# A recommendation tower on one core: the first groups' operands picked by TensorE, later pair products, their first operand copied to PSUM

## The chip, the cores and the metric

The kernel runs on one core of a Trainium2 chip. The metric is the time of one execution on the device in microseconds; smaller is better. A core has five engines with queues of their own: TensorE (PE in the profile, its weight loads PEld), VectorE (DVE), ScalarE (ACT), GpSimd (POOL) and SyncE (SP), which here only issues DMAs. They wait for one another through semaphores alone.

## The reference

For each of 512 samples 40 embedding rows of 16 floats are gathered, three layers of pairwise interactions follow, and an MLP. Cut to what matters:

```python
e = jnp.stack([tbl_f[ids[:, f]] for f in range(40)], axis=1)   # [512, 40, 16]
x = e
for k in (k0, k1, k2):                  # k0 [128,40,40], k1 and k2 [128,128,40]
    x = jnp.einsum('bhd,bmd,ohm->bod', x, e, k)
    outputs.append(jnp.sum(x, axis=-1))
h = jnp.concatenate([*outputs, dense_ctx], axis=1)
h = jnp.maximum(h @ W_top1 + b_top1, 0.0)
h = jnp.maximum(h @ W_top2 + b_top2, 0.0)
return h @ W_top3
```

All of it is in float32. The first `x` is `e` itself, so layer 1 is symmetric in its two factors.

## The kernel before

The 512 samples are worked in 16 groups `g` of 32; a group's columns are 32 samples x 16 = 512, one PSUM buffer (2 KB a partition). Every engine runs a program of its own, and the order of work inside a group is fixed by tables of bank numbers: a group has 40 banks `q`, and each engine does its side work of the next group after the bank that a table names.

**Gathering.** GpSimd fetches the embedding rows by eleven indirect DMAs a group (`gather`, L616) into `rows_in`. SyncE scatters them into `x0_t` (feature on the partition, L188), replicates that to 128 partitions (L195), and from it loads shifted views: `second` for t = 0 to 6 (L204, four buffers) and `first` (L211, three DMAs, one buffer).

**Layer 1.** VectorE multiplies `second` by `first` (`product`, L449, seven for a group, after the banks of `PROD_Q`), and TensorE multiplies each product by its part of `k0` (`pair_matmul`, L272, after the banks of `PAIR_Q`), adding up in `ps_x1`. ScalarE rounds the sum to `x1_hi` (L524), VectorE takes the rest, `x1_lo` (L453), and a sum for the MLP (`z0_sum`, L458).

**Layer 2.** In bank `q` TensorE multiplies 128 columns of `x1` by 4 features' worth of `k1`, in three matmuls of high and low parts (L287 to L289), into one of five buffers `ps_y`. VectorE or ScalarE then takes the bank out (`OWNER`: 18 banks V, 22 banks S in a group). VectorE multiplies by the sample's `x0_g` and adds (L428, four instructions a bank). ScalarE scales (L505): the first two of a tile go to `sums`, the others to `scaled`, and GpSimd adds those (L641), 14 a group. Between its first adds GpSimd issues the gathers of group g+2, two after each. A tile is ten banks; after a tile VectorE reduces its sums to `x2_k` (`reduce_x2`, L437, which waits for the tile's last GpSimd add) at banks 6, 16, 26 and 36. TensorE multiplies `x2_k` by a block-diagonal `blocks` (the gram matmul, L298, after the banks of `GRAM`: 0, 10, 20 and 30), and ScalarE copies the result into `gram`.

**Layer 3 and the MLP** run for the first half of the samples between the banks of groups 8 and 9, and for the second half at the end.

**The start.** SyncE and ScalarE load indices and weights. ScalarE rounds `k1` to `k1_hi` (L570), VectorE takes `k1_lo` in one instruction (L469), TensorE warms up with 12 matmuls (L367), and group 0's products and pair matmuls run ahead of its first bank. The weights of the later layers (`k2` and seven more) stand in SyncE's queue after group 1's `first`.

In the profile a digit inside a name is left out: `x_hi` is `x1_hi`, `ps_y` any of the five buffers, `k_lo` is `k1_lo`.

Of the kernel before, what the change touches and what calls it, by code (L numbers as in the profile page):

```python
# [6 lines left out]
P = 128  # L7
GB = 32
# [45 lines left out]
X0B_Q = [9 if g == TURN + 1 else 5 for g in range(G)]  # L54
# [4 lines left out]
LAYER3_Q, LAYER3_STEPS = 13, 27  # L59
MLP1_Q, MLP2_Q, MLP3_Q = ((3, 6), (13, 16)), (22, 24), 30  # L60
# [16 lines left out]
def build(nc, ids, base, table, dense_t, k0a, k0b, k1, k2, w1, w1d, b1, w2, b2, w3, ident_in, mask_in, out):  # L77
    with ExitStack() as ctx:
# [42 lines left out]
        k1_stage = gram[:].rearrange("h m b -> h (m b)")[:, 0:M * H]  # L121
        pairs_b = scaled[:].rearrange("p a c -> p (a c)")[0:ROWS, 0:NPAIR * H]
# [57 lines left out]
        def _(sp):  # L180
            def scatter(g):
                sp.wait_ge(gathered[g % 2], 16 * TG * (g // 2 + 1))
                if g >= 2:
                    sp.wait_ge(x0g_full, g - 1)
                    sp.wait_ge(prod_ready, (g - 1) * NPAIR)
# [48 lines left out]
            scatter(0)
            replicate(0)
            load_second(0, 0)
            load_first(0)
            for t in range(1, NPAIR):
# [6 lines left out]
            load_first(1)
            for dst, src in ((k2_sb, k2), (w1_sb, w1), (w1d_sb, w1d), (w2_sb, w2), (w3_sb, w3), (b1_sb, b1),
                             (b2_sb, b2), (dense_sb, dense_t)):
                sp.dma_start(dst[:], src).then_inc(late_in, 16)
# [17 lines left out]
        def _(pe):  # L266
            def pair_matmul(L, t):
# [33 lines left out]
            def x0_blocks(g, grams):  # L301
                pe.wait_ge(x0m_in, 16 * SH * (g + 1))
# [34 lines left out]
            def mlp1(h, o):  # L337
# [5 lines left out]
                mlp1_begin(h, o, dst)  # L343
# [352 lines left out]
```

## Time and profile before

| | |
|---|---|
| median of 3 runs | 741.25 us (738.47 to 741.58) |
| profiled execution | 740.05 us, of which the span of instructions is 738.1 us |
| TensorE busy | 672.4 us, 91% of the span |
| VectorE busy | 579.4 us, 78% |
| GpSimd busy | 486.3 us, 66% |
| ScalarE busy | 437.0 us, 59% |
| DMA moved | 46.59 MB, mean 63 GB/s |

The first bank's first matmul starts 51.13 us into the span; the first banks of the groups after it start at 101.31, 139.91 and from there about every 38.5 us. Busy shares are means over the whole span, and the waits of an engine matter only where the work that ends last waits with it. So the reading goes by stage: the start, group 0, the regular groups, the two groups with layer 3 and the MLP in them, and the tail.

### The profile page before, as it was taken

What the parts mean: (1) busy time and instruction counts of PE and PEld (TensorE: products, weight loads), DVE (VectorE), ACT (ScalarE), POOL (GpSimd) and SP (SyncE); (2) the same over time, 40 slices, a digit from 0 to 9 for tenths busy, and PEclk for the clock granted to TensorE, in tenths of its full rate; (3) what the DMA queues carried; (4) which work ended last, traced back from release to release, by engine and by line L of the source; (5) the groups of instructions that cost most, each with busy time, mean ns of one, the idle gap of its engine ahead of it and who ended that gap; (6) DMA issues with size and microseconds to landing.
All of it is one profiled execution on the core that took longest, in us unless ns stands there. A gap on an engine that the chain in (4) does not pass through costs nothing.

```text
span 738.1 us, 10207 instructions
## 1 busy us (share of the span) xinstructions
PE 672.4 (91%) x2612; PEld 482.8 (65%) x2612; DVE 579.4 (78%) x1364; ACT 437.0 (59%) x1524; POOL 486.3 (66%) x406
## 2 busy tenths in 40 slices
PE   0275899999999999999999999999999999999998
PEld 0233576767676767676677867776666666777776
DVE  1243698799999999899997566797999989889810
ACT  3013476757576767767673554676767675768801
POOL 5815668686878777777777356477777778455600
PEclk9988999999999999999999999999999999999989
DMA  6147321323122221313131211211313131300000
GB/s 200 23 115 264 91 83 36 81 50 83 48 75 56 52 79 33 97 18 111 21 97 26 76 43 13 77 49 30 98 19 111 21 96 25 105 19 1 1 1 0
DMA packets 58169, 46.59 MB, mean 63 GB/s; under 512 B 37910, under 2 KB 40560, under 8 KB 57856
## 3 DMA queue, kind: packets, MB, share of 16 engines
q1 hardware_dynamic: 52066, 41.14, 20.1%
q0 software_dynamic: 5632, 1.33, 2.1%
q10 hardware_dynamic: 414, 3.48, 1.3%
q8 instruction: 21, 0.34, 0.2%
q14 instruction: 36, 0.29, 0.1%
HBM read 8.95 MB, written 0.00 MB: 12 GB/s over the span
## 4 chain that ended last, share of the span: by engine, by line
PE 41%; POOL 21%; DMA 11%; SPq 9%; DVE 8%; issue 7%; ACT 3%; DVEq 0%; POOLq 0%; ACTq 0%
POOL rows_in L616 13%; PE ps_y L287 9%; PE ps_y L288 9%; PE ps_y L289 8%; POOL sums L641 8%; PE ps_z L315 5%; PE ps_x L272 4%; SPq L204 3%; PE ps_tail L298 3%; DVE sums L428 3%; DVE x_k L437 2%; DVE prod L449 2%; DMA second<-x_t 2%; DMA x_t<-rows_in 2%; DMA rows_in<-table,idx 2%
## 5 line engine op out<-in xcount | busy, mean ns | idle before, releaser
L641 POOL TENSOR_TENSOR sums<-sums,scaled 128x512 f32<-128x512 f32 x224 | 289.0, 1293 | 167.4 <-ACT scaled L505 153.7
L428 DVE SCALAR_TENSOR_TENSOR sums<-ps_y,x_g,sums 128x128 f32<-128x128 f32 x1152 | 315.1, 339 | 46.8 <-PE ps_y L289 36.9
L287 PE MATMUL ps_y<-k_hi,x_hi 128*128 128x512 f32 x640 | 314.0, 491 | 1.5 <-DVE x_lo L453 1.5
L505 ACT ACTIVATE scaled<-ps_y,x_g 128x128 f32<-128x128 f32 x896 | 251.2, 392 | 87.9 <-PE ps_y L289 85.6
L288 PE MATMUL ps_y<-k_lo,x_hi 128*128 128x512 f32 x640 | 253.4, 396 | 0.0
L289 PE MATMUL ps_y<-k_hi,x_lo 128*128 128x512 f32 x640 | 253.1, 395 | 0.0
L505 ACT ACTIVATE sums<-ps_y,x_g 128x128 f32<-128x128 f32 x512 | 146.8, 373 | 135.0 <-PE ps_y L289 134.4
L616 POOL DMA_INDIRECT rows_in<-table,idx x176 | 196.4, 1116 | 43.0 <-issue 30.0
L449 DVE TENSOR_TENSOR prod<-second,first 120x512 f32<-120x512 f32 x112 | 133.5, 1192 | 52.2 <-DMA first<-x_t 44.2
L287 PEld LDWEIGHTS ps_y<-k_hi,x_hi 128*128 128x128 f32 x640 | 120.8, 189 | 57.8 <-DVE sums L428 16.1
L288 PEld LDWEIGHTS ps_y<-k_lo,x_hi 128*128 128x128 f32 x640 | 120.9, 189 | 47.5 <-issue 21.7
L289 PEld LDWEIGHTS ps_y<-k_hi,x_lo 128*128 128x128 f32 x640 | 120.7, 189 | 29.4
L437 DVE TENSOR_REDUCE x_k<-sums 128x128 f32<-128x1024 f32 x64 | 126.3, 1973 | 8.4 <-issue 4.4
L272 PE MATMUL ps_x<-prod,pairs 120*128 120x512 f32 x224 | 118.2, 614 | 11.8 <-DVE prod L449 11.8
L298 PE MATMUL ps_tail<-blocks,x_k 128*128 128x328 f32 x128 | 48.9, 464 | 15.9 <-DVE x_k L437 15.9
L272 PEld LDWEIGHTS ps_x<-prod,pairs 120*128 120x128 f32 x224 | 42.8, 195 | 27.2 <-issue 15.2
L315 PE MATMUL ps_z<-gram,k_sb 128*128 128x256 f32 x160 | 41.8, 398 | 0.7 <-ACT gram L534 0.6
L298 PEld LDWEIGHTS ps_tail<-blocks,x_k 128*128 128x128 f32 x128 | 21.5, 188 | 31.1 <-DVE x_k L437 28.0
L315 PEld LDWEIGHTS ps_z<-gram,k_sb 128*128 128x128 f32 x160 | 32.0, 201 | 9.8 <-issue 4.5
L308 PE MATMUL ps_tail<-ident,x_t 40*128 40x40 f32 x64 | 7.2, 239 | 32.3 <-DMA x_t<-rows_in 31.5
L534 ACT ACTIVATE gram<-ps_tail 128x328 f32<-128x328 f32 x64 | 29.6, 463 | 5.7 <-PE ps_tail L298 5.7
L308 PEld LDWEIGHTS ps_tail<-ident,x_t 40*128 40x128 f32 x64 | 5.3, 143 | 38.2 <-issue 38.2
(52 smaller groups left out, 115.1 us busy)
## 6 DMA issues: line engine op xcount, KB each, us to landing
second<-x_t SPq DMA_DIRECT2D x112, 240.0 KB, 3.5
first<-x_t SPq DMA_DIRECT2D x48, 80.0 KB
rows_in<-table,idx POOLq DMA_INDIRECT x176
gram<-k ACTq DMA_DIRECT2D x1, 2560.0 KB, 12.1
x_t<-x_t SPq DMA_DIRECT2D x32, 80.0 KB
k_sb<-k SPq DMA_DIRECT2D x1, 2560.0 KB
blocks<-x_g SPq DMA_DIRECT2D x128, 10.0 KB
x_t<-rows_in SPq DMA_DIRECT2D x32, 27.5 KB
```

The lines of the kernel that those rows point to most:

```text
L272: pe.matmul(ps_x1[:], pairs[:, t * H:(t + 1) * H], prod[:, t % PR, :], start=(t == 0), stop=(t == NPAIR - 1)).then_inc(pair_mm, 1)
L287: pe.matmul(y[:], hi, k1_hi[:, ks], start=True, stop=False)
L288: pe.matmul(y[:], hi, k1_lo[:, ks], start=False, stop=False)
L289: pe.matmul(y[:], lo, k1_hi[:, ks], start=False, stop=True).then_inc(full, 1)
L298: pe.matmul(ps_tail[:, 0:GW], x2_k[:, n % X2R, :], blocks[:, g % 2, k, :], start=True, stop=True).then_inc(gram_full, 1)
L315: ins = pe.matmul(ps_z[:, 0:HB], k2_sb[:, m * H:(m + 1) * H], gram[:, m, :], start=(m == 0), stop=(m == M - 1))
L428: dve.scalar_tensor_tensor(out=acc, in0=y, scalar=s, in1=acc, op0=ALU.mult, op1=ALU.add).then_inc(mac_done, 1)
L437: dve.tensor_reduce(x2_k[:, n % X2R, :], sums[:, n % NJ].rearrange("p s o -> p o s"), AX.X, ALU.add).then_inc(x2_ready, 1)
L449: dve.tensor_tensor(prod[:, t % PR, :], second[:, t % SLOTS, :], first[:], ALU.mult).then_inc(prod_ready, 1)
L505: ins = act.activation(dst[:, i * H:(i + 1) * H], ps_y[q % YR][:, i * H:(i + 1) * H], ACT.Copy, scale=x0_g[:, g % GR * DG + j, n * MB + i: ...
L616: pool.indirect_dma_start(rows_in[0:n, g % 2, t * D:(t + 1) * D], None, table, bass.IndirectOffsetOnAxis(ap=idx[0:n, c:c + 1], axis=0)).th ...
L641: pool.tensor_tensor(dst, dst, scaled[:, add % SR, :], ALU.add).then_inc(pool_added, 1)
```

## The change

Five things are changed.

1. *The first two groups' operands.* SyncE no longer scatters and replicates groups 0 and 1. A table of selectors (120x744, zeros and ones) is loaded, and TensorE picks: three f32 matmuls of `rows_in` with selectors give `x0_t` (into `ps_y[0]`), three more give `first` (into `ps_x1`), and nine more give `second` for t = 1 to 3. ScalarE copies `x0_t` and `first` to SBUF, and the first four products of group 0 read `ps_y`. Group 1's `x0_t` is picked after bank 4 of group 0. The warm-up has 9 matmuls for 12.
2. *`k1_lo`* is computed in ten pieces instead of one: VectorE first waits for group 0's gathers, does three pieces, then one after each product.
3. *Order in a group.* Products stand at banks 15 to 27 instead of 4 to 22, pair matmuls at 20 to 32 instead of 9 to 27, `x1_high`, `x1_low` and `z0_sum` at 34, 36 and 38 instead of 29, 31 and 33.
4. *`first` in PSUM.* For all groups but 0, 9 and 10, ScalarE copies `first` into `ps_z` after bank 12 (`first_out`), and products read that. SyncE issues `first` right after the first load of `second`.
5. *Late weights* are issued in SyncE's turn of group 1 instead of ahead of all turns; and in the MLP the dense part comes ahead of the `z0` part.

The core of the diff:

```diff
-WARM_UP = 12
-PROD_Q = (4, 7, 10, 13, 16, 19, 22)
-PAIR_Q = (9, 12, 15, 18, 21, 24, 27)
-X1_HIGH_Q, X1_LOW_Q, Z0_Q = 29, 31, 33
+WARM_UP = 9
+PICKED = 4
+PICK_Q = 4
+PROD_Q = (15, 17, 19, 21, 23, 25, 27)
+PAIR_Q = tuple(q + 5 for q in PROD_Q)
+FIRST_Q = 12
+X1_HIGH_Q, X1_LOW_Q, Z0_Q = 34, 36, 38
-X0B_Q = [9 if g == TURN + 1 else 5 for g in range(G)]
+X0B_Q = [9 if g in (0, TURN + 1) else 5 for g in range(G)]
+IN_SBUF = (0, TURN + 1, TURN + 2)
+IN_PSUM = tuple(L for L in range(G) if L not in IN_SBUF)
...
+            def pick(g, base, n, dst):
+                for j in range(SH):
+                    rows = -(-(GB - j) // SH)
+                    ins = pe.matmul(dst[0:n, :].rearrange("p (b d) -> p b d", d=D)[:, j::SH, :],
+                                    selectors[:, base[j]:base[j] + n],
+                                    rows_in[:, g % 2, 0:rows * D].rearrange("p (t d) -> p t d", d=D),
+                                    start=True, stop=True)
+                return ins
...
-            pe.wait_ge(small_in, 16 * 2)
-            x0_blocks(0, 0)
             pe.wait_ge(k1h_ready, 1)
             for _ in range(WARM_UP):
-                pe.matmul(ps_y[0][:], k1_hi[:, 0:H], k1_hi[:, 0:COLS], start=True, stop=True)
+                pe.matmul(ps_y[YR - 1][:], k1_hi[:, 0:H], k1_hi[:, 0:COLS], start=True, stop=True)
+            pe.wait_ge(selectors_in, 16)
+            pick_x0(0, ps_y[0])
+            pick(0, [SH * P + j * ROWS for j in range(SH)], ROWS, ps_x1).then_inc(first_picked, 1)
+            for t in range(1, PICKED):
+                pick(0, [j * P + t for j in range(SH)], ROWS, ps_y[t]).then_inc(second_picked, 1)
...
-                dve.tensor_tensor(prod[:, t % PR, :], second[:, t % SLOTS, :], first[:], ALU.mult).then_inc(prod_ready, 1)
+                src = second[:, t % SLOTS, :] if L or t >= PICKED else ps_y[t][0:ROWS, :]
+                dve.tensor_tensor(prod[:, t % PR, :], src, ps_z[0:ROWS, :] if L in IN_PSUM else first[:],
+                                  ALU.mult).then_inc(prod_ready, 1)
...
             dve.wait_ge(k1h_ready, 1)
-            dve.tensor_tensor(k1_lo[:], k1_stage, k1_hi[:].bitcast(F32), ALU.subtract).then_inc(k1l_ready, 1)
+            dve.wait_ge(gathered[0], 16 * TG)
+            for c in range(CHUNKS - NPAIR):
+                k1_low(c)
             for t in range(NPAIR):
                 product(0, t)
+                k1_low(CHUNKS - NPAIR + t)
...
+            def first_out(L):
+                act.wait_ge(first_in, 16 * SH * L)
+                act.wait_ge(prod_ready, L * NPAIR)
+                if L == 1:
+                    act.wait_ge(x0_copied, 2)
+                elif L == TURN + 3:
+                    act.wait_ge(y_ready, 1)
+                act.activation(ps_z[0:ROWS, :], first[:], ACT.Copy).then_inc(first_copied, 1)
```

How VectorE's rows move. Ahead of group 0's first bank (`k_lo` is the low part of `k1`, `prod` a product), the kernel before has:

```order
L466 COPY blocks<-mask 128x64
L469 TENSOR_TENSOR k_lo<-gram,k_hi 128x5120
L449 TENSOR_TENSOR prod<-second,first 120x512 x7
L453 TENSOR_TENSOR x_lo<-ps_x,x_hi 128x512
L458 TENSOR_REDUCE z_sb<-ps_x 128x32
```

and the changed kernel, of which the first product's rows are shown:

```order
L525 COPY blocks<-mask 128x64
L518 TENSOR_TENSOR k_lo<-gram,k_hi 128x512 x3
L503 TENSOR_TENSOR prod<-ps_y,first 120x512
L518 TENSOR_TENSOR k_lo<-gram,k_hi 128x512
L503 TENSOR_TENSOR prod<-ps_y,first 120x512
```

The one long instruction is cut into ten, and it now stands behind the gathers and between the products.

Inside group 0, VectorE's rows from its first bank on, with the products of group 1 among the multiply-adds (`sums<-ps_y,x_g,sums`, four for a bank) and the reductions of a tile (`x_k<-sums`). Before:

```order
L428 SCALAR_TENSOR_TENSOR sums<-ps_y,x_g,sums 128x128 x8
L449 TENSOR_TENSOR prod<-second,first 120x512
L428 SCALAR_TENSOR_TENSOR sums<-ps_y,x_g,sums 128x128 x8
L449 TENSOR_TENSOR prod<-second,first 120x512
L428 SCALAR_TENSOR_TENSOR sums<-ps_y,x_g,sums 128x128 x4
L449 TENSOR_TENSOR prod<-second,first 120x512
```

and now:

```order
L473 SCALAR_TENSOR_TENSOR sums<-ps_y,x_g,sums 128x128 x28
L503 TENSOR_TENSOR prod<-second,ps_z 120x512
L482 TENSOR_REDUCE x_k<-sums 128x128
L473 SCALAR_TENSOR_TENSOR sums<-ps_y,x_g,sums 128x128 x4
L503 TENSOR_TENSOR prod<-second,ps_z 120x512
L473 SCALAR_TENSOR_TENSOR sums<-ps_y,x_g,sums 128x128 x4
```

The first product has moved behind seven banks, the products follow one another with a single bank between, and each reads `ps_z`.

SyncE's queue, at the place where the late weights stood (`k_sb` to `dense_sb`), before:

```order
L204 DMA second<-x_t 120x512 x4
L211 DMA first<-x_t 40x512 x3
L248 DMA k_sb<-k 128x5120
L248 DMA w_sb<-w 128x1536
```

and now, one turn later:

```order
L228 DMA first<-x_t 40x512 x3
L219 DMA second<-x_t 120x512 x6
L240 DMA blocks<-x_g 16x4x40 x8
L267 DMA k_sb<-k 128x5120
L267 DMA w_sb<-w 128x1536
```

They have moved behind group 2's `second` and `blocks`, ahead of the scatter of group 3.

## Rows read from the trace of the kernel before

**Rows 1.** Busy time by stage: start, group 0, group 1, 2-7, 8-9, 10-14.
```profile
core 0: us, PE busy (x) PEld busy (x) DVE busy (x) ACT busy (x) POOL busy (x), PEclk, DMA share, GB/s
0.00:51.13 51.13, 14.13 (x30) 7.40 (x31) 14.73 (x13) 6.65 (x4) 28.29 (x28) 0.93 0.41 120
51.13:101.31 50.18, 39.42 (x143) 27.82 (x143) 29.59 (x78) 24.98 (x90) 25.61 (x23) 0.90 0.53 158
101.31:139.91 38.60, 37.06 (x147) 26.88 (x146) 34.37 (x85) 26.47 (x96) 30.27 (x26) 1.00 0.14 31
139.91:371.13 231.22, 225.24 (x877) 159.46 (x876) 219.48 (x511) 158.91 (x566) 181.23 (x151) 1.00 0.25 63
371.13:476.94 105.81, 104.47 (x426) 77.52 (x425) 73.13 (x172) 56.63 (x198) 60.23 (x51) 1.00 0.22 57
476.94:668.67 191.73, 186.75 (x731) 133.50 (x730) 177.06 (x426) 132.44 (x472) 139.45 (x115) 1.00 0.22 55
```

**Rows 2.** Timeline of the start: start us, us, engine, line, what, [idle before].
```profile
13.94 4.47 ACT L570 ACTIVATE k_hi<-gram 128x5120 fp32r<-128x5120 f32 x1 [10.41 <-DMA gram<-k]
...
18.45 5.49 DVE L469 TENSOR_TENSOR k_lo<-gram,k_hi 128x5120 fp32r<-128x5120 f32 x1 [3.80 <-ACT k_hi L570]
...
18.66 6.13 POOL L616 DMA_INDIRECT rows_in<-table,idx  x1 [0.30 <-issue]
...
32.03 4.75 PE L367 MATMUL ps_y<-k_hi 128*128 128x512 f32 x12
...
39.96 0.69 DVE L449 TENSOR_TENSOR prod<-second,first 120x512 f32<-120x512 f32 x1 [16.02 <-DMA first<-x_t]
...
49.67 0.60 ACT L524 ACTIVATE x_hi<-ps_x 128x512 fp32r<-128x512 f32 x1 [17.23 <-PE ps_x L272]
...
50.30 0.69 DVE L453 TENSOR_TENSOR x_lo<-ps_x,x_hi 128x512 fp32r<-128x512 f32 x1 [2.58 <-ACT x_hi L524]
...
51.13 0.47 PE L287 MATMUL ps_y<-k_hi,x_hi 128*128 128x512 f32 x1 [1.50 <-DVE x_lo L453]
```

**Rows 3.** The chain that ended last, two pieces: start us, us, what.
```profile
25.10 2.21 DMA rows_in<-table,idx
...
68.03 11.98 DMA second<-x_t
```

**Rows 4.** Timeline of TensorE in group 0.
```profile
66.73 2.04 PE L272 MATMUL ps_x<-prod,pairs 120*128 120x512 f32 x2 [7.78 <-DVE prod L449]
```

**Rows 5.** Timeline of group 4, whose first bank starts at 216.99: TensorE and VectorE.
```profile
223.09 1.23 DVE L449 TENSOR_TENSOR prod<-second,first 120x512 f32<-120x512 f32 x1 [1.41 <-DMA first<-x_t]
...
225.11 1.02 PE L272 MATMUL ps_x<-prod,pairs 120*128 120x512 f32 x2
...
226.21 0.39 PE L288 MATMUL ps_y<-k_lo,x_hi 128*128 128x512 f32 x1
...
226.44 0.40 PE L289 MATMUL ps_y<-k_hi,x_lo 128*128 128x512 f32 x1
...
227.26 0.82 PE L298 MATMUL ps_tail<-blocks,x_k 128*128 128x328 f32 x2 [0.43 <-DVE x_k L437]
...
229.80 2.34 DVE L449 TENSOR_TENSOR prod<-second,first 120x512 f32<-120x512 f32 x1
...
238.43 0.82 PE L298 MATMUL ps_tail<-blocks,x_k 128*128 128x328 f32 x2 [0.57 <-DVE x_k L437]
```

**Rows 6.** Timeline of group 1, from 101.31 to 139.91: GpSimd, VectorE and TensorE.
```profile
106.79 1.29 POOL L641 TENSOR_TENSOR sums<-sums,scaled 128x512 f32<-128x512 f32 x1 [1.62 <-ACT scaled L505]
...
109.56 0.98 POOL L616 DMA_INDIRECT rows_in<-table,idx  x1 [0.31 <-issue]
...
117.97 1.32 POOL L616 DMA_INDIRECT rows_in<-table,idx  x1 [0.31 <-issue]
...
130.97 1.92 DVE L437 TENSOR_REDUCE x_k<-sums 128x128 f32<-128x1024 f32 x1 [2.76 <-POOL sums L641]
...
132.95 0.82 PE L298 MATMUL ps_tail<-blocks,x_k 128*128 128x328 f32 x2 [1.54 <-DVE x_k L437]
```

More of the change, by code:

```diff
@@ L74, with build @@
 AX = mybir.AxisListType
-def build(nc, ids, base, table, dense_t, k0a, k0b, k1, k2, w1, w1d, b1, w2, b2, w3, ident_in, mask_in, out):
+def build(nc, ids, base, table, dense_t, k0a, k0b, k1, k2, w1, w1d, b1, w2, b2, w3, ident_in, mask_in, select_in, out):
     with ExitStack() as ctx:
@@ L231, in _ @@
             sp.dma_start(base_sb[:], base).then_inc(idx_in, 16)
+            sp.dma_start(selectors, select_in).then_inc(selectors_in, 16)
             for dst, src in ((ident, ident_in), (mask, mask_in)):
                 sp.dma_start(dst[:], src).then_inc(small_in, 16)
[L234 to L238, printed above, removed]
+            for t in range(PICKED, NPAIR):
                 load_second(0, t)
             lay_blocks(0)
-            scatter(1)
-            replicate(1)
-            for t in range(SLOTS):
+            load_second(1, 0)
+            load_first(1)
+            for t in range(1, SLOTS):
                 load_second(1, t)
[L245 to L248, printed above, removed]
             for g in range(G):
@@ L256, in _ @@
                     replicate(g + 2)
-                    for t in range(SLOTS):
+                    load_second(g + 2, 0)
+                    load_first(g + 2)
+                    for t in range(1, SLOTS):
                         load_second(g + 2, t)
-                    load_first(g + 2)
                 if g == TURN + 1:
@@ L266, in _, with pick_x0 @@
         def _(pe):
+            def pick(g, base, n, dst):
[6 more added lines that the diff above has]
+                return ins
+            def pick_x0(g, dst):
+                pe.wait_ge(gathered[g % 2], 16 * TG)
+                pick(g, [j * P for j in range(SH)], P, dst).then_inc(x0_picked, 1)
             def pair_matmul(L, t):
@@ L342, in mlp1 @@
                     pe.wait_ge(h1_ready, h * O1 + 2)
[L343 removed]
+                mlp1_dense(h, o, dst)
+                mlp1_z0(h, o, dst)
                 mlp1_z1(h, o, dst)
@@ L375, in _ @@
                     bank(g, q)
+                    if g == 0 and q == PICK_Q:
+                        pick_x0(1, ps_z)
                     if g + 1 < G and q in PAIR_Q:
@@ L402, in _ @@
                     pe.wait_ge(scaled_ready, G * NS)
-                mlp1_begin(1, o, ps_h1[o][:, 0:HB])
+                mlp1_dense(1, o, ps_h1[o][:, 0:HB])
+            for o in range(O1):
+                mlp1_z0(1, o, ps_h1[o][:, 0:HB])
             gram_block(NT - 1, G)
@@ L578, in _ @@
                         scale_bank(g, q)
+                    if g == 0 and q == PICK_Q + 1:
+                        x0_out(1, ps_z)
                     if g + 1 < G and q == X0B_Q[g] + 2:
@@ L585, in _ @@
                         x1_high(g + 1)
+                    if g + 1 in IN_PSUM and q == FIRST_Q:
+                        first_out(g + 1)
                     if g == TURN and q == LAYER3_Q:
@@ L665 @@
         lay_b.append(np.where(twice[:, None], np.zeros((), k0.dtype), k0[:, m, h].T))
+    select = np.zeros((SH, M, SELW), np.float32)
+    col, lane = np.arange(P), np.arange(ROWS)
+    for s in range(SH):
+        select[s, col % M, s * P + col] = 1
+        select[s, (lane - NPAIR * (lane // M)) % M, SH * P + s * ROWS + lane] = 1
     ids = np.zeros((G, TG * SH, M), np.int32)
```

87 lines of the change are left out of this document (66 added, 21 removed).

## The prediction, made before the changed kernel ran

> **What bounds the kernel now.** I read the busy times by stage first [rows 1]. Between 101 and 669 us TensorE is busy 96 to 99% of each stage, so time can come from three places: the 51.1 us ahead of the first bank, group 0 (50.2 us, where the seven groups after it take 38.6 and 231.2/6 = 38.5 each), and whatever TensorE still waits inside a regular group.
>
> The timeline of the start [rows 2] shows a chain without slack. VectorE computes the whole low part of `k1` in one instruction (18.45, 5.49 us). The tenth gather of group 0, issued by GpSimd at 18.66, lasts 6.13 us instead of 0.98 and ends as that instruction does. The last gather starts at 25.10 and lands 2.2 us later [rows 3]. Then come scatter, replication and the loads of `second` and `first`; the first product starts at 39.96 after 16.02 us of idle time. Seven products, seven pair matmuls, `x_hi` and `x_lo` lead to the first bank at 51.13.
>
> In group 0 the first product of group 1 reaches TensorE only at 66.73, after 7.78 us of waiting [rows 4]. SyncE has put the late weights (3.9 MB by their shapes) in its queue just ahead of three loads of `second`; the first of these, issued at 68.03, lands 11.98 us later [rows 3]. The granted clock of the two stages is 0.93 and 0.90, so part of the work also ran at the lower of the two levels (1.2 GHz) [rows 1].
>
> A regular group [rows 5] has two waits of TensorE, both ahead of a gram matmul: 0.43 and 0.57 us by the row, for a reduction of VectorE. It is late because the first product waits 1.41 us for `first`, and because products read two SBUF tiles while GpSimd works: one takes 2.34 us instead of 0.69. The steps of a bank are 0.23 us apart (226.21, 226.44), so bank 10 is through at 226.68, and the gram starts at 227.26: the real loss is 0.15 above the row's idle time, 0.6 and 0.7 us, 1.3 us a group.
>
> Group 1 [rows 6] shows the next limit. Its `first` came early, so both waits are absent, yet the group still takes 38.6 us: the reduction of tile 1 waits 2.76 us for GpSimd's seventh add, and the gram at bank 30 starts at 132.95 after 1.54 us of idle time. GpSimd fits eleven gathers between its first seven adds.
>
> **The change, stage by stage.**
>
> *Ahead of the first bank.* The table of selectors is 120x744x4 B = 0.36 MB beside some 3.5 MB of `k1`, `k0` and indices that arrive by 13.9 us, so I put `k1` 1.2 us later: `k_hi` runs from 15.1 to 19.6. VectorE now holds `k_lo` back until the gathers have landed, so the tenth gather takes 0.98 and the last starts at 18.66+0.98+0.30 = 19.9 and lands at 22.2. The warm-up of 9 matmuls, from 12 in 4.75 us, ends near 23.4; this is later than the landing and decides. A pick is three small f32 matmuls, 512 columns in all. The nearest row is a pair matmul, also 512 f32 columns, 0.86 us (225.11 to 226.21 is the pair and the bank's first matmul, less 0.23 for that one) [rows 5]. Three starts in place of one: between 0.86 and 2.6, I take 1.1. `x0_t` is then copied by 25.5 and `first` by 26.6 (two copies by ScalarE at 0.60 each, the row of `x_hi`). From there VectorE alternates a product (0.69) with a tenth of `k_lo` (5.49/10 = 0.55), some 1.15 a pair with the usual overlap: the seventh product ends at 26.7 + 6x1.15 + 0.69 = 34.3. The three products that still load `second` are issued at 25.5 and need it from 31: covered. One pair matmul (0.86 + 0.2), `x_hi` 0.60 and `x_lo` 0.69 with their handovers put the first bank at **36.8 instead of 51.1: -14.3**. Bounds: 34.5 if the picks cost 0.86 and the copies overlap better, 40 if they cost 2.
>
> *Group 0.* Group 1's picks stand after bank 4, 2.9+0.7 us in, at 40.4. Their eleven gathers follow the last of group 0 (19.9) at 1.29 us apiece, with an index addition between, so the last starts near 34.7, plus what VectorE takes from GpSimd: ten pieces of `k_lo` (5.5 us) and three products from SBUF (2.1). All of it would land them at 44.5, none of it at 36.9; I take a third, 39.4, so no wait. No wait of 7.8 us is left, the late weights are gone from this group, and the group runs like a regular one without two of its four gram matmuls and with a pick more: by the chain of the next part, first add 0.6 us earlier than in a regular group, **37.6 instead of 50.2: -12.6**. Bounds: 37 and 42 (late gathers).
>
> *Regular groups.* Products read `ps_z`, so just one input is in SBUF. `x_lo`, with one PSUM input, takes the same 0.69, so VectorE sheds the waits for `first` and the long products, and both gram waits at banks 10 and 20 disappear: worth 1.3 to 1.6 us if nothing followed. But GpSimd's chain follows [rows 6]. In group 1 the first add starts 5.5 us into the group, and the seventh ends just ahead of the reduction that waited for it, 29.5 us in. Gathers beside a product take 1.24 to 1.32, others 0.98. Without such collisions one add and two gathers take 1.29+0.17+0.98+0.31+0.98+0.02 = 3.75; five of these, the sixth add with the last gather (2.4) and the seventh add (1.3) end at 5.5+18.8+2.4+1.3 = 28.0. From there to the gram is 2.1 us (130.9 to 132.95), from the gram to the next group's first bank 139.91-132.95 = 6.96 in group 1, where no pair matmul was left. Now the pair of bank 32 stands there: +0.86. Sum 28.0+2.1+6.96+0.86 = **37.9 instead of 38.55**. The freed 1.3 us come back as about 1 us at bank 30. The later `x_lo` (bank 36, behind a reduction) ends at about 37.3 by the same rows, just inside. Groups 1 to 7: 265.4 for 269.8, **-4.4**. Groups 10 to 13 likewise and group 14, which gathers nothing and is bound by TensorE and `x_lo`, at 37.1: 188.7 for 191.7, **-3.0**.
>
> ScalarE's new copy (0.6) waits for `first` at bank 12, about 12.5 us into a group. `first` landed 6.1 us in before, and now goes out ahead of three loads of `second`; behind the copy stand banks 13 to 18, and TensorE is five buffers ahead at most. In group 2 it is tighter: the late weights now go out at about 100 in group 1, and if the queue drains as slowly as before (5 us of issues and 12 more until 80.0), the scatter for group 3 lands at about 117, when bank 5 of group 2 wants it, and `first` a microsecond after bank 12. I add nothing, and 5 us to the upper end.
>
> *Groups 8 and 9.* They are TensorE's own, with layer 3 and the first half's MLP between banks; their products keep SBUF. Pairs used to stand ahead of two waits (the gram copies that bank 13 of group 8 and bank 9 of group 9 want) and so were partly free; now they come later. I take 106.8 for 105.8, **+1.0**. The tail waits for the last reduction either way: 0.
>
> **Sum:** -14.3-12.6-4.4+1.0-3.0 = -33.3 us on a device time of 740.05 (span 738.1): 706.8. The median of the runs shown is 741.25, 1.2 above it, the runs 738.5 to 741.6; I say 707.
>
> **One rule weighed.** The 6.13 us gather inside a 5.49 us product of two SBUF tiles says that such an instruction keeps GpSimd from issuing a gather. The Trainium skill (SBUF — State Buffer, Who interferes with whom) says that a VectorE instruction with two SBUF inputs contends with GpSimd instructions that read SBUF, and adds, as inferred, that writing DMA descriptors is not hindered by it. By that the gathers would gain nothing from products out of PSUM. The row speaks against the inferred half, and it enters as a rival.
>
> **Rivals.**
> - *As above* (55%): 699 to 713.
> - *The gathers don't get shorter* (10%): the seventh add ends at 29.4, a group takes 1.4 more, 39.3. Eleven groups and group 0: **723**. For it: no product out of PSUM has run beside a gather here. Against it: the multiply-adds, which read one PSUM and one SBUF tile, run beside gathers of 0.98 throughout [rows 6].
> - *GpSimd does not gate at all* (8%): a group is TensorE's own time, group 1's 38.6 less its wait of 1.54+0.15: 36.9. Eleven groups at -1.0: **696**. Against it: group 1's 2.76 us wait.
> - *The start gains less* (20%): picks at the lower clock, late gathers for group 1, a collision of the late weights with group 2. Each costs 2 to 5 us; two of them: **714**.
> - *Slower than before* (3%): ScalarE's copy blocks. If `first` lands x us after bank 12 in every regular group, each bank 13 to 18 slips, and beyond 2 us of buffer x is lost: 13 groups need x = 4.6 to eat the 33 us. It would have to land 17 us into the group instead of 6: e.g. 15 per group, **745**. Nothing in the rows is that late.
> - *Something unforeseen in between* (4%).
>
> The range of 699 to 720 leaves out the extreme 2 in 10. Less than 0.5% (3.7 us) can't be told from no change here: faster 0.96, same 0.01, slower 0.03.
>
> **What would show it.** Right: tenth gather near 1 us; first bank at 36 to 38; group 1's first bank near 74; regular groups at 37.9 with no wait at banks 10 and 20 and one of about 1 us at bank 30, released by a reduction that waited for GpSimd; products at 0.69 throughout. Wrong: a regular group at 36.9 or at 39.3; ScalarE's copy to `ps_z` waiting for `first`; TensorE waiting ahead of the picks of group 1 or ahead of the transposes in group 2.

## The result, and the profile after

The changed kernel takes 714.16 us (median of 4, 713.96 to 716.31) against 741.41 (median of 4, 738.47 to 743.15) beside it: ratio 0.9664, 95% interval 0.963 to 0.9697. I had said 707, with 699 to 720 around it: a gain of 33. By the medians 27 came, by the two profiled executions 26, and the stages below are those of the profiled ones.

The profiled execution has a span of 712.0 us for 738.1. By stage, as in [rows 1] and with the stretches cut at the same first banks, the tail added:

```profile
core 0: us, PE busy (x) PEld busy (x) DVE busy (x) ACT busy (x) POOL busy (x), PEclk, DMA share, GB/s
0.00:37.42 37.42, 15.37 (x57) 9.81 (x58) 14.70 (x22) 7.85 (x6) 24.79 (x28) 1.00 0.47 132
37.42:75.41 37.99, 37.07 (x148) 26.91 (x148) 28.51 (x77) 26.28 (x94) 26.74 (x25) 1.00 0.29 73
75.41:113.93 38.52, 37.32 (x147) 26.83 (x147) 32.33 (x86) 26.70 (x97) 28.84 (x26) 1.00 0.49 153
113.93:345.36 231.43, 223.96 (x877) 160.85 (x877) 193.83 (x511) 160.06 (x572) 172.95 (x151) 1.00 0.26 65
345.36:453.23 107.87, 104.73 (x424) 77.46 (x425) 69.33 (x171) 56.44 (x199) 59.33 (x51) 1.00 0.21 54
453.23:644.61 191.38, 186.37 (x730) 134.12 (x730) 161.65 (x426) 133.37 (x477) 133.44 (x115) 1.00 0.22 55
644.61:712.00 67.39, 62.78 (x264) 49.51 (x264) 31.53 (x86) 30.27 (x105) 20.34 (x16) 0.97 0.00 1
```

| stage | before | predicted | after | change |
|---|---|---|---|---|
| ahead of the first bank | 51.13 | 36.8 | 37.42 | -13.7 |
| group 0 | 50.18 | 37.6 | 37.99 | -12.2 |
| groups 1 to 7 | 269.8 | 265.4 | 269.95 | +0.1 |
| groups 8 and 9 | 105.81 | 106.8 | 107.87 | +2.1 |
| groups 10 to 14 | 191.73 | 188.7 | 191.38 | -0.35 |
| group 15 to the end | 69.43 | 69.4 | 67.39 | -2.0 |

The gain lies in the first 75 us; what the later stages give and take adds up to 0.2. VectorE sheds 25.6 us of work in groups 2 to 7 (193.83 for 219.48 in the column DVE) and the stage doesn't get shorter: that is the question of this study.

The start, the timeline that answers to [rows 2]:

```profile
16.03 4.47 ACT L645 ACTIVATE k_hi<-gram 128x5120 fp32r<-128x5120 f32 x1 [12.50 <-DMA gram<-k]
...
18.91 0.98 POOL L701 DMA_INDIRECT rows_in<-table,idx  x1 [0.30 <-issue]
20.20 0.98 POOL L701 DMA_INDIRECT rows_in<-table,idx  x1 [0.30 <-issue]
...
22.62 1.89 DVE L518 TENSOR_TENSOR k_lo<-gram,k_hi 128x512 fp32r<-128x512 f32 x3 [5.67 <-DMA rows_in<-table,idx]
...
24.29 1.03 PE L285 MATMUL ps_y<-rows_in,sums 120*128 120x176 f32 x6
...
26.93 0.69 DVE L503 TENSOR_TENSOR prod<-ps_y,first 120x512 f32<-120x512 f32 x1 [2.42 <-ACT first L648]
...
36.67 0.69 DVE L508 TENSOR_TENSOR x_lo<-ps_x,x_hi 128x512 fp32r<-128x512 f32 x1 [1.25 <-ACT x_hi L599]
...
37.42 0.50 PE L317 MATMUL ps_y<-k_hi,x_hi 128*128 128x512 f32 x1 [1.41 <-DVE x_lo L508]
```

The tenth gather takes 0.98 us for 6.13, and the first product starts at 26.93 for 39.96. From landing (22.62) to first product it is now 4.3 us.

Group 5, whose first bank starts at 229.79, is a regular group; the timeline that answers to [rows 5, 6]:

```profile
248.90 0.67 DVE L503 TENSOR_TENSOR prod<-second,ps_z 120x512 f32<-120x512 f32 x1
249.47 0.98 POOL L701 DMA_INDIRECT rows_in<-table,idx  x1 [0.30 <-issue]
...
256.68 5.38 POOL L726 TENSOR_TENSOR sums<-sums,scaled 128x512 f32<-128x512 f32 x4
258.07 1.92 DVE L482 TENSOR_REDUCE x_k<-sums 128x128 f32<-128x1024 f32 x1 [3.27 <-issue]
260.05 0.82 PE L328 MATMUL ps_tail<-blocks,x_k 128*128 128x328 f32 x2 [0.92 <-DVE x_k L482]
262.11 1.02 PE L300 MATMUL ps_x<-prod,pairs 120*128 120x512 f32 x2
...
264.57 1.13 DVE L473 SCALAR_TENSOR_TENSOR sums<-ps_y,x_g,sums 128x128 f32<-128x128 f32 x4 [0.88 <-PE ps_y L319]
265.62 2.04 DVE L482 TENSOR_REDUCE x_k<-sums 128x128 f32<-128x1024 f32 x1
267.56 0.68 DVE L508 TENSOR_TENSOR x_lo<-ps_x,x_hi 128x512 fp32r<-128x512 f32 x1
...
268.30 0.50 PE L317 MATMUL ps_y<-k_hi,x_hi 128*128 128x512 f32 x1 [0.27 <-DVE x_lo L508]
```

Products take 0.67 and gathers 0.98 beside each other. The waits at banks 10 and 20 are gone, and one of about 1.1 us has come at bank 30 (260.05, 30.26 us into the group, where I had 30.1). The reduction ahead of it names no releaser in its row; it starts at 258.07, and the first of the four adds at 256.68, GpSimd's seventh, ends by then (5.38/4 = 1.35). All of that was forecast. The last four rows were not: `x_lo` ends at 268.24, 38.45 into the group instead of 37.3, and TensorE waits for it at the group's boundary. The last matmul of bank 39 starts at 267.63 and would have made room 0.23 later, at 267.86, so 0.44 is lost, and the matmul behind 268.30 comes 0.34 later instead of 0.23: 0.55 us in all. Over the whole kernel the two waits of TensorE stand in the list of lines so:

```profile
L317 PE MATMUL ps_y<-k_hi,x_hi 128*128 128x512 f32 x640 | 305.2, 477 | 5.2 <-DVE x_lo L508 5.2
L328 PE MATMUL ps_tail<-blocks,x_k 128*128 128x328 f32 x128 | 47.6, 454 | 11.3 <-DVE x_k L482 11.1 <-ACT x_g L582 0.2
```

### The profile page after: what moved, and what is told of

Same layout as the page of the kernel before. It is cut to its first block, busy times and chain, and to the rows that moved or that the text cites. A ratio compares the mean times of both kernels' runs of the same rounds, so it can differ in the third digit from the quotient of the medians.

```text
span 712.0 us, 10301 instructions
## 1 busy us (share of the span) xinstructions
PE 667.6 (94%) x2645; PEld 485.5 (68%) x2645; DVE 531.9 (75%) x1373; ACT 441.0 (62%) x1540; POOL 466.4 (66%) x406
## 4 chain that ended last, share of the span: by engine, by line
PE 38%; POOL 32%; issue 13%; DVE 11%; ACT 5%; DMA 1%; POOLq 0%; SPq 0%; ACTq 0%; DVEq 0%
POOL rows_in L701 20%; POOL sums L726 13%; PE ps_y L317 8%; PE ps_y L319 7%; PE ps_y L318 7%; DVE x_k L482 7%; PE ps_z L348 5%; PE ps_x L300 4%; PE ps_tail L328 4%; DVE sums L473 2%; ACT scaled L567 2%; ACT sums L567 2%; DVE x_lo L508 1%; PE ps_z L386 1%; DVE prod L503 1%
## 5 line engine op out<-in xcount | busy, mean ns | idle before, releaser
L473 DVE SCALAR_TENSOR_TENSOR sums<-ps_y,x_g,sums 128x128 f32<-128x128 f32 x1152 | 318.7, 341 | 81.0 <-PE ps_y L319 74.0
L317 PE MATMUL ps_y<-k_hi,x_hi 128*128 128x512 f32 x640 | 305.2, 477 | 5.2 <-DVE x_lo L508 5.2
L567 ACT ACTIVATE scaled<-ps_y,x_g 128x128 f32<-128x128 f32 x896 | 248.1, 403 | 84.5 <-PE ps_y L319 82.6
L701 POOL DMA_INDIRECT rows_in<-table,idx x176 | 176.8, 1005 | 43.0 <-issue 30.0
L319 PEld LDWEIGHTS ps_y<-k_hi,x_lo 128*128 128x128 f32 x640 | 120.3, 188 | 29.2
L300 PE MATMUL ps_x<-prod,pairs 120*128 120x512 f32 x224 | 114.3, 593 | 0.1
L503 DVE TENSOR_TENSOR prod<-second,ps_z 120x512 f32<-120x512 f32 x91 | 61.1, 672 | 0.0
L328 PEld LDWEIGHTS ps_tail<-blocks,x_k 128*128 128x128 f32 x128 | 23.4, 191 | 32.7 <-DVE x_k L482 21.1
L348 PE MATMUL ps_z<-gram,k_sb 128*128 128x256 f32 x160 | 39.2, 380 | 1.6 <-ACT gram L609 1.6
L348 PEld LDWEIGHTS ps_z<-gram,k_sb 128*128 128x128 f32 x160 | 30.1, 189 | 10.8 <-issue 6.3
L400 PE MATMUL ps_y<-k_hi 128*128 128x512 f32 x9 | 3.9, 611 | 20.6 <-ACT k_hi L645 20.6
L400 PEld LDWEIGHTS ps_y<-k_hi 128*128 128x128 f32 x9 | 2.8, 327 | 21.2 <-ACT k_hi L645 20.6
```

Source lines behind the costliest of these rows:

```text
L300: pe.matmul(ps_x1[:], pairs[:, t * H:(t + 1) * H], prod[:, t % PR, :], start=(t == 0), stop=(t == NPAIR - 1)).then_inc(pair_mm, 1)
L317: pe.matmul(y[:], hi, k1_hi[:, ks], start=True, stop=False)
L319: pe.matmul(y[:], lo, k1_hi[:, ks], start=False, stop=True).then_inc(full, 1)
L328: pe.matmul(ps_tail[:, 0:GW], x2_k[:, n % X2R, :], blocks[:, g % 2, k, :], start=True, stop=True).then_inc(gram_full, 1)
L348: ins = pe.matmul(ps_z[:, 0:HB], k2_sb[:, m * H:(m + 1) * H], gram[:, m, :], start=(m == 0), stop=(m == M - 1))
L473: dve.scalar_tensor_tensor(out=acc, in0=y, scalar=s, in1=acc, op0=ALU.mult, op1=ALU.add).then_inc(mac_done, 1)
```

## The experiments

My theory after the result: a regular group has two waits chained to one another. GpSimd's seventh add is late (it has eleven gathers in front of it), so TensorE waits at bank 30. That delays bank 34, whose multiply-adds and then a 2.0 us reduction stand ahead of `x_lo` on VectorE, so TensorE waits again at the boundary. The rivals are that only one of the two counts, or neither. Each run had its own runs of the kernel before beside it (medians 737.2, 736.3 and 737.9, for 741.4 above), and the ratios are to those. Runs on top of the changed kernel are compared with it by their times and by the length of a group in the profiles.

**1. `x_lo` one bank earlier, ahead of the reduction.**

```diff
-X1_HIGH_Q, X1_LOW_Q, Z0_Q = 34, 36, 38
+X1_HIGH_Q, X1_LOW_Q, Z0_Q = 34, 35, 38
```

> Base: the changed kernel. VectorE computes x_lo after bank 35, ahead of the reduction of bank 36, instead of behind it; nothing else moves. Theory (two chained waits): in a regular group TensorE loses 0.43 us at the group boundary plus 0.1 us in the first matmul because x_lo stands behind a 2.0 us reduction, and apart from that about 1.1 us at bank 30. With x_lo ahead, the boundary wait goes: a regular group takes 38.0 for 38.5, 15 groups at 0.45 to 0.5 give about -7 us (707.4 for 714.2), and the wait at bank 30 stays at about 1.1 us. Rival A (bank 30 alone sets the period, the boundary wait only takes up slack): no change, 714. Rival B (TensorE's own work is the limit): no change either.

Measured: 706.9 us, ratio 0.9587 (0.9554 to 0.962). A regular group takes 37.97 for 38.5 (group 4, columns of [rows 1]). `x_lo` had cost what the boundary showed, and the wait at bank 30 stays.

```profile
189.31:227.28 37.97, 37.06 (x148) 26.89 (x147) 32.12 (x86) 26.76 (x96) 28.85 (x26) 1.00 0.25 63
```

**2. Three gathers later.**

```diff
+GATHERS = {0: (0, 1), 1: (2, 3), 2: (4, 5), 3: (6, 7), 4: (8,), 9: (9, 10)}
...
-                        for t in (2 * slot, 2 * slot + 1):
-                            if g + 2 < G and t < TG:
+                        for t in GATHERS.get(slot, ()):
+                            if g + 2 < G:
```

> Base: the changed kernel. GpSimd issues three of the eleven gathers (the ninth alone behind the fifth add, the tenth and eleventh behind the tenth add) later, so that only nine stand ahead of its seventh add. Theory: the seventh add ends about 2.4 us earlier (25.8 us into the group for 28.2), the reduction is ready before TensorE asks for it, the wait at bank 30 (1.1 us) vanishes, the wait for x_lo at the boundary stays or grows slightly: a regular group takes 37.5 for 38.5, 12 groups, -12.6 us, 701.5. Rival A (bank 30's wait is the only one that counts): 37.0 a group, 697. Rival B (x_lo alone sets the period): no change, 714.

Measured: 701.5 us, ratio 0.9519 (0.9485 to 0.9552), a regular group 37.32. TensorE no longer waits at bank 30: in group 5, which starts at 224.08, the gram comes 29.2 us in and its row has no idle time. What is left above run 3's group is the wait for `x_lo`.

```profile
253.28 0.71 PE L329 MATMUL ps_tail<-blocks,x_k 128*128 128x328 f32 x2
```

**3. Both.**

> Base: the changed kernel, with both edits: x_lo ahead of the reduction, and three gathers later. Theory (two chained waits): both waits vanish, a regular group takes TensorE's own time, 36.95 us for 38.5; 12 groups at -1.55 and 3 at -0.5 give -20 us, 694. Rival A: 697, as without the move of x_lo. Rival B: 707, as with the move of x_lo alone.

Measured: 694.98 us, ratio 0.9436 (0.9403 to 0.947). Two groups of this kernel, group 2 and group 5 (columns of [rows 1]):

```profile
111.11:149.20 38.09, 37.05 (x148) 26.88 (x146) 32.26 (x86) 26.80 (x96) 28.83 (x26) 1.00 0.30 75
185.98:222.77 36.79, 36.79 (x147) 26.95 (x146) 32.17 (x86) 26.69 (x96) 28.81 (x26) 1.00 0.26 66
```

In group 5 TensorE is busy for all of the 36.79 us, and no matmul row of the group shows idle time. The savings add up: -0.5 and -1.2 alone, -1.7 together. So both waits counted, and both rivals that keep one of them fall. Group 2 has a wait of another kind, that of ScalarE's copy to `ps_z`, by the timeline:

```profile
120.75 2.26 SPq L229 DMA_DIRECT2D first<-x_t  x3
124.87 0.60 ACT L593 ACTIVATE ps_z<-first 120x512 f32<-120x512 f32 x1 [1.31 <-DMA first<-x_t]
```

**4. Products from SBUF, at the later places.** `IN_SBUF` holds all groups, so `first` isn't copied.

```diff
-IN_SBUF = (0, TURN + 1, TURN + 2)
+IN_SBUF = tuple(range(G))
```

> Base: the changed kernel. No group copies first to PSUM: all products read two SBUF tiles, at the same later banks as in the changed kernel. Theory: products beside a gather take 1.2 to 2.3 us again and the gathers or adds 1.3 or more, the seventh add ends 1.3 us later, and a regular group takes about 39.8 for 38.5: 12 groups, +15 us, 729. Rival (products from PSUM give nothing, VectorE's idle time ahead of the reduction takes up long products): 714, within 2 us.

Measured: 746.76 us, ratio 1.0135 (1.0099 to 1.017): slower than the kernel before. A regular group takes 40.8. Its rows in group 4, which starts at 202.09:

```profile
226.65 1.32 POOL L701 DMA_INDIRECT rows_in<-table,idx  x1 [0.30 <-issue]
228.07 1.77 DVE L503 TENSOR_TENSOR prod<-second,first 120x512 f32<-120x512 f32 x1
229.44 1.19 POOL L701 DMA_INDIRECT rows_in<-table,idx  x1 [0.16 <-POOL sums L726]
...
233.97 0.82 PE L328 MATMUL ps_tail<-blocks,x_k 128*128 128x328 f32 x2 [2.55 <-DVE x_k L482]
234.88 1.68 DVE L503 TENSOR_TENSOR prod<-second,first 120x512 f32<-120x512 f32 x1
236.61 1.13 PE L300 MATMUL ps_x<-prod,pairs 120*128 120x512 f32 x2 [0.42 <-DVE prod L503]
```

I had expected 729. The gram at bank 30 comes at 31.88 for 30.26: +1.6, where I had 1.3. Six of the group's eleven gathers take 1.19 to 1.32 us, 1.7 us more together, and the adds keep their 1.28 to 1.31. I had left out the seventh product: it takes 1.68 beside GpSimd's adds, and TensorE waits for it at bank 32, another 0.7. So the read from PSUM is worth 32 us at these places. Without it the whole change is a loss of 1%: this kernel still reaches group 2 22 us earlier than the kernel before (78.96 for 101.31), and loses 29 us from there on, as a regular group takes 40.8 for 38.55.

**5. `k_lo` in one instruction, straight after `k_hi`.**

```diff
-            dve.wait_ge(gathered[0], 16 * TG)
-            for c in range(CHUNKS - NPAIR):
-                k1_low(c)
+            dve.tensor_tensor(k1_lo[:], k1_stage, k1_hi[:].bitcast(F32), ALU.subtract).then_inc(k1l_ready, CHUNKS)
             for t in range(NPAIR):
                 product(0, t)
-                k1_low(CHUNKS - NPAIR + t)
```

> Base: the changed kernel. VectorE computes k_lo again in one instruction of 5.49 us as soon as k_hi is there (about 20.5 us), without waiting for the gathers; products then follow one another. The last gather of group 0 starts at 20.20 in the changed kernel, 0.3 us ahead of that moment. Theory (the instruction keeps gathers from being issued): that gather lasts until 26 and lands at 28.3, picks start at 28.5 for 24.3, seven products at 0.69 instead of 1.20 apart give 1.5 us back, first bank at 40 for 37.4; the gathers of group 1 start after 26 and still come in time: +2.6 us, 716.8. If the last gather escapes because it had begun: first bank at 35.9, but group 1's last gather starts at 40 and its picks wait 2.5 us in group 0: 715. Rival (the late k_lo was needless, k_hi's own lateness protects all the gathers): first bank at 35.9, no wait, 712.7.

Measured: 713.9 us, ratio 0.9689 (0.9657 to 0.9722), no different from the changed kernel's 714.16. The first bank starts at 37.01, group 0 takes 39.02.

```profile
20.01 0.98 POOL L698 DMA_INDIRECT rows_in<-table,idx  x1 [0.31 <-issue]
...
20.39 5.80 DVE L528 TENSOR_TENSOR k_lo<-gram,k_hi 128x5120 fp32r<-128x5120 f32 x1 [3.62 <-ACT k_hi L642]
21.02 5.48 POOL L702 TENSOR_TENSOR idx<-ids_sb,base_sb 120x165 int32<-120x165 int32 x1
...
42.46 1.14 PE L285 MATMUL ps_z<-rows_in,sums 120*128 120x176 f32 x6 [1.69 <-DMA rows_in<-table,idx]
```

The gather that had begun 0.38 us ahead, the last of group 0, kept its 0.98. GpSimd's next instruction, an addition of 0.47 elsewhere, took 5.48, and the gathers of group 1 behind it cost TensorE 1.69 in group 0. The products gained less than I thought, since the pair matmuls then stood behind the picks of `second`. By the stages the first 76 us are 0.6 longer than with the hold; in the time of the kernel, holding `k_lo` back is worth nothing here that can be measured.

**6. The same hold in the kernel before.** One line, `dve.wait_ge(gathered[0], 16 * TG)`, ahead of its `k1_lo`.

> Base: the kernel before. VectorE waits for group 0's gathers ahead of its single k_lo instruction; nothing else. Theory: the tenth gather takes 0.98 for 6.13 us, the last lands at 22.2 for 27.3, the scatter, replication and loads of the start end 5.1 us earlier, k_lo runs from 22.3 to 27.8 beside them, first bank at 46.0 for 51.1 and -5.1 us in all (the picks then stand for the other 8.6 of the 13.7 us that the start gained). Rival (k_lo beside the loads delays them or the pair products, or the gathers of group 1 behind it come late for group 0): the start gains 2 or less, or group 0 gives it back.

Measured: 731.25 us against 736.27, ratio 0.9929 (0.9894 to 0.9964). First bank at 45.59 for 51.13, -5.5.

```profile
19.39 0.92 POOL L617 DMA_INDIRECT rows_in<-table,idx  x1 [0.30 <-issue]
...
21.72 5.49 DVE L470 TENSOR_TENSOR k_lo<-gram,k_hi 128x5120 fp32r<-128x5120 f32 x1 [6.45 <-DMA rows_in<-table,idx]
22.40 5.66 POOL L617 DMA_INDIRECT rows_in<-table,idx  x1 [0.31 <-issue]
...
34.72 0.69 DVE L449 TENSOR_TENSOR prod<-second,first 120x512 f32<-120x512 f32 x1 [7.51 <-DMA first<-x_t]
```

The delay moves to a gather of group 1, which has time: group 0 takes 50.41 for 50.18. Landing to first product takes 13.0 us here (21.72 to 34.72) and 4.3 in the changed kernel. The other 8.2 us of the start (45.59 to 37.42) are put down to the picks by this difference alone; no run has the picks without the rest of the change.

**7. Only the late weights moved, in the kernel before.** The eight loads go to SyncE's turn `g == 1`, ahead of `scatter`, as in the change.

> Base: the kernel before. The eight late weights go out in SyncE's turn of group 1 instead of ahead of all turns; nothing else. Theory: the three loads of second for group 1 no longer stand behind 3.9 MB, the wait of 7.78 us of TensorE in group 0 shrinks to what the gathers of group 1, their scatter and replication leave, group 0 takes 43 to 46 us for 50.2, -4 to -7 us in all. Rival (the scatter and replication of group 1 set that wait, not the weights): group 0 within 1 us of 50.2. If the weights collide with group 2 or 3 there, one of them takes more than 38.6.

Measured: 736.6 us against 736.27, ratio 0.9995 (0.9967 to 1.0023). Groups 0 to 2, with the columns of [rows 1]:

```profile
51.87:96.72 44.85, 38.16 (x142) 27.48 (x143) 30.92 (x78) 24.98 (x90) 26.32 (x23) 0.92 0.27 66
96.72:135.42 38.70, 37.08 (x147) 26.88 (x146) 34.16 (x85) 26.49 (x96) 30.36 (x26) 1.00 0.48 154
135.42:178.49 43.07, 39.85 (x148) 28.50 (x146) 34.32 (x87) 26.50 (x96) 29.84 (x26) 0.92 0.26 68
```

Group 0 gains 5.3 us and group 2 loses 4.5: its first product waits 5.97 us for `first` behind the weights. By itself the move pays nothing. In the changed kernel group 2 takes 38.50: there the first product stands 11 banks later, and `first` is also issued ahead of three loads of `second`. Which of the two spares the group was not run apart.

**8. Pair matmuls together.** On top of run 3. The late weights also go out one turn earlier, in that of group 0.

```diff
-PAIR_Q = tuple(q + 5 for q in PROD_Q)
+PAIRS = {22: (0, 1), 26: (2, 3), 30: (4, 5), 32: (6,)}
...
-GRAM = [((0, DG * g - 2), (10, DG * g - 1), (20, DG * g), (30, DG * g + 1)) for g in range(G)]
+GRAM = [((0, DG * g - 2), (10, DG * g - 1), (22, DG * g), (30, DG * g + 1)) for g in range(G)]
```

> Base: the kernel with x_lo ahead of the reduction and three gathers later (694.98 us, a regular group 36.79 us). Pair matmuls stand two, two, two and one after banks 22, 26, 30 and 32 instead of one after each of seven banks, the gram matmul of bank 20 moves to bank 22, and the late weights go out in SyncE's turn of group 0, behind group 2's first and second. Theory: each return from a pair matmul to the bank's matmuls costs 0.40 us (0.635 for 0.231 us in the first matmul of the bank behind it), three fewer returns a group give -1.2: a regular group takes 35.6, and group 2 loses its 1.3 us of waiting for first: 15 x -1.2 - 1.3 = -19, 676. Rival (VectorE, busy 34 us a group, or the five buffers of banks set the time when TensorE stays away for 2 us at a time): a regular group above 36.3, 687 or more.

Measured: 702.68 us, ratio 0.9525 (0.9493 to 0.9556): 8 us slower than run 3, and the theory falls. A group takes 37.35; TensorE in group 4:

```profile
208.57 0.50 PE L318 MATMUL ps_y<-k_hi,x_hi 128*128 128x512 f32 x1 [0.31 <-DVE sums L475]
...
214.44 1.88 PE L301 MATMUL ps_x<-prod,pairs 120*128 120x512 f32 x4
215.75 0.80 PE L318 MATMUL ps_y<-k_hi,x_hi 128*128 128x512 f32 x1
```

There is no cost of returning. A pair matmul is counted as two matmuls in its row (x2), 0.43 each; the row of the matmul behind it begins 0.41 before the second is over, and carries that time (0.80 where it takes 0.39). What I had taken for a cost of each return was the pair's own second half, and two pair matmuls in a row (x4) show it once: 214.44 to 215.75 plus 0.41 is 1.72, twice 0.86. The new wait at 208.57, ahead of bank 22, is for a bank buffer that VectorE hasn't emptied: run 3 has a pair and a gram matmul after bank 20, here TensorE has neither between banks 11 and 22 and outruns it. It costs 0.6, which is what the group is longer by. Group 1 took 41.94 here, as a product waited 5.6 us for `second`: with the weights in the turn of group 0, its last loads stood behind them.

**9. Earlier places, but `first` in PSUM**, in ten groups of the changed kernel.

```diff
+LATE_PLACES = (PROD_Q, PAIR_Q, FIRST_Q, X1_HIGH_Q, X1_LOW_Q, Z0_Q)
+EARLY_PLACES = ((7, 10, 12, 14, 17, 19, 22), (12, 14, 17, 19, 22, 24, 27), 5, 29, 31, 33)
+PLACES = [EARLY_PLACES if g in (3, 4, 5, 6, 7, 10, 11, 12, 13, 14) else LATE_PLACES for g in range(G)]
```

> Base: the changed kernel. In ten groups (3 to 7 and 10 to 14) first is copied to PSUM after bank 5 and products, pair matmuls, x_hi and x_lo return to earlier banks (products 7 to 22, pairs 12 to 27, 29, 31, 33); the other groups keep the places of the changed kernel, so that the read from PSUM stays and only the places change. Theory: GpSimd's seventh add still ends 28.2 us into the group and the gram at bank 30 starts at 30.3, but no pair matmul (0.86) stands behind it and x_lo is far from the boundary (0.53): a regular group takes 30.3 + 6.9 = 37.2 for 38.5, nine groups (3 to 7 and 10 to 13) at -1.3 give -12, 702. Rival (the places don't matter, GpSimd's chain sets the time wherever pairs stand): 38.5 a group, 714. Rival (products beside earlier adds and gathers delay GpSimd): a group at 39 or more.

Measured: 701.81 us, ratio 0.9504 (0.947 to 0.9538). Groups 3 to 7 and 10 to 13 take 37.2 to 37.3. Group 5 starts at 228.99:

```profile
259.25 0.82 PE L331 MATMUL ps_tail<-blocks,x_k 128*128 128x328 f32 x2 [0.15 <-DVE x_k L485]
```

That is again 30.26 us into the group: GpSimd's chain is the same, and only what stands behind it has gone. So the later places cost 1.3 us a group (38.5 to 37.2), which is what the read from PSUM had won (38.55 in the kernel before to 37.2 here).

**10. Run 3 with the weights split.** `k2` goes out in four pieces in the turns of groups 1 to 4, the seven small weights in that of group 5.

> Base: the kernel with x_lo ahead of the reduction and three gathers later (694.98 us). k2 is loaded in four pieces in SyncE's turns of groups 1 to 4, the seven small weights in the turn of group 5. Theory: the 38.09 us of group 2 there are a wait of ScalarE for first (1.31 us) behind 3.9 MB of weights; split, no group waits and all take 36.8: -1.3 us, 693.7. Rival (first is late in group 2 for another reason): group 2 stays at 38.1. If a piece of 0.65 MB is still too much, groups 2 to 6 each take a few tenths more.

Measured: 692.38 us, ratio 0.938 (0.9342 to 0.9418), the fastest of all. Group 2, then groups 3 to 7, with the same columns:

```profile
111.26:148.06 36.80, 36.80 (x147) 26.98 (x146) 32.25 (x86) 26.69 (x96) 28.80 (x26) 1.00 0.32 84
148.06:332.06 184.00, 184.00 (x731) 134.85 (x730) 161.03 (x426) 133.44 (x476) 144.16 (x126) 1.00 0.30 81
```

TensorE is busy throughout; from here only less work for it makes such a group shorter. Group 2 gains the 1.3 us expected. The median fell by 2.6, and the weights are not shown to be the cause of the rest: between the two profiles group 9 also differs (53.33 for 54.46), at a granted clock of 1.00 for 0.97, and the tail the other way.

## Why the prediction was right, and where it was wrong

- **Start, -14.3 said, -13.7 measured.** The tenth gather, the first bank and the first group boundary (75.41, I had said 74) came as forecast or near it. But one reason was wrong in its cause. `k1` landed 2.1 us later (16.03 for 13.94), not 1.2, so `k_hi` ended at 20.5, when the last gather had started. VectorE could no longer have stood in the way of a gather of group 0: in run 5 the hold is gone, and the tenth and the eleventh keep their 0.98. The mechanism itself is real: run 6 has it in the kernel before, worth 5.5 of first bank. Picks were shorter (0.87) than I took (1.1), and landing, warm-up and products came later. That these errors nearly cancel is luck.
- **Group 0, -12.6 said, -12.2 measured.** No wait for the picks, gathers in time: the last started at 36.67, 2.0 behind the undisturbed 34.7, where I had allowed 2.5. The weights' part of the gain is 5.3 us by run 7. About 2.4 us is TensorE's own busy time in this stage, 39.42 before at a granted clock of 0.90 and 37.07 after at 1.00; run 7, at 0.92, has 38.16, so the two parts overlap. The rest was not taken apart.
- **Regular groups, 37.9 said, 38.5 measured: this step failed.** The wait at bank 30 was right in place and size. The step that missed is "the later `x_lo` ends at about 37.3 by the same rows, just inside". The chain behind the late bank 30 was not followed on VectorE: bank 34 starts at 33.88, its multiply-adds run from 34.78 to 35.91, the reduction to 37.87, `x_lo` to 38.45. The trace of the kernel before already spoke against 37.3. In its group 1 the same reduction ends 38.85 us into the group, after TensorE had gone on:

```profile
138.15 2.01 DVE L437 TENSOR_REDUCE x_k<-sums 128x128 f32<-128x1024 f32 x1
```

  There nothing of the next group's first bank stood behind it; the change put `x_lo` there. Run 1 gives back 0.5 of it; with the 0.15 at bank 30 that is the missing 0.6. In groups 1 to 7 and 10 to 14 it adds up to 7.2 us, and the whole came out 7 above 707. The other misses (+0.6 at the start, +0.4 in group 0, +1.1 in groups 8 and 9, -2.0 in the tail) cancel, by luck. "Just inside" by 0.6 us, at the end of a chain with a stall of 1 us in it, was no margin.
- **Where the freed time went.** VectorE's 1.3 to 1.6 us a group were real; of my two takers, GpSimd's chain and the pair behind it, run 2 shows the first and run 9 the second. Of the 1.3 us that run 9 gives back, `x_lo` is 0.5 by run 1, which leaves 0.8 for the pair (0.86).
- **Groups 8 and 9, +1.0 said, +2.1 measured.** 0.4 is the wait for `x_lo` in group 9, which run 1 removes (53.34 for 53.76). Another 0.85 is in group 9's wait for the gram copy at bank 9: TensorE gets going again 14.9 us in, as before, but has waited 1.69 for 0.84. The pair matmul that had stood ahead of it was wholly free there, where I had "partly". The remaining 0.8 was not taken apart.
- **Tail, 0 said, -2.0 measured, and not a merit of the change.** Layer 3's 80 rows take 19.8 us before and 17.3 after:

```profile
706.40:726.20 19.80, 19.75 (x80) 17.03 (x81) 0.00 (x0) 0.36 (x1) 0.00 (x0) 0.87 0.00 1
```

```profile
682.80:700.10 17.30, 17.23 (x80) 15.22 (x81) 0.00 (x0) 0.38 (x1) 0.00 (x0) 1.00 0.01 1
```

  The first fence is the kernel before, the second the changed one; the granted clock is 0.87 and 1.00. The lower level fell into layer 3 in one profile and, in the other, into the few matmuls ahead of it, where TensorE waits for the last reduction. Run 7 has the tail's code of the kernel before and took 17.2 us there at 1.00, run 6, with that same code, 20.0 at 0.86. It is 2.5 to 2.8 us either way, by execution.
- **The rule weighed.** By the half that the Trainium skill calls inferred (SBUF — State Buffer, Who interferes with whom), gathers would gain nothing from products out of PSUM. Run 4 decides against that forecast: with two SBUF inputs six of eleven gathers take 1.19 to 1.32 for 0.98, which is 1.6 of the 2.3 us that a group is longer; the rest is the seventh product, held beside the adds. A gather reads `idx` from SBUF, and whether that reading or the writing of its descriptors is held, these runs don't separate. That a VectorE instruction with one SBUF input doesn't contend outside its 2-port modes (the Trainium skill, SBUF — State Buffer, Who interferes with whom) agrees with the trace: 0.67 and 0.98 side by side throughout. The same section of the Trainium skill says that the order of issue decides who blocks; run 5 agrees, with a gather that had begun at 20.01 untouched and the addition at 21.02 held for 5.48; `k_lo`, which began beside that gather, took 5.80 for 5.49.
- **The rivals.** "The start gains less" and "the gathers don't get shorter" didn't happen. The collision of the late weights with group 2, which I had priced at the upper end, did not show in the changed kernel, but was near: in run 3, where the groups are shorter, it shows (ScalarE waits 1.31 us), and in the kernel before it is 4.5 (run 7).

## What to carry to other kernels

Follow a new wait forward through every engine that stands behind it before calling a later instruction "just inside": here a stall of 1 us at bank 30 reached the group's boundary through one bank, one reduction and one subtraction. Work taken off an engine gives time only where nothing else keeps its successor waiting; at the later places the 25 us that VectorE shed bought nothing until three gathers and one subtraction changed places, and then the group fell to TensorE's own time. And try the parts alone: with `first` in PSUM, the later places were a loss of 1.3 us a group, moving the weights alone was worth 0, and the hold of `k_lo` was worth 5 us in one kernel and nothing in the other.

## What the runs showed of the hardware that I had not expected

- A plain addition on GpSimd (120x165, int32, 0.47 us alone) takes 5.48 us beside a VectorE instruction of two SBUF inputs (run 5), as a gather does (5.66 in run 6); a gather begun 0.38 us ahead of that instruction takes its 0.98.
- The row of the matmul behind a pair or gram matmul in f32 begins before that one's second half is over (0.80 or 0.64 us long for 0.39). Costs are to be read from start to start over the whole stretch, not from one row.
- Layer 3 takes 17.2 us (run 7, granted clock 1.00) or 19.8 and 20.0 us (the kernel before, 0.87; run 6, 0.86) with the same code, by where the lower clock level falls.
